# Banded attention: probabilities transposed on VectorE, and the first chunk's values woven into the second chunk's pairs

## What was changed

- VectorE's block transpose (32x32 blocks within the 128 x 512 tile) writes the turned probabilities to SBUF; TensorE's transposes and ScalarE's copies of them go.
- The normalised tokens are loaded in two copies shifted by 32 rows (`xs`) in place of overlapping windows of 64; a step of weighted values is eight 32-row matmuls of 512 columns that accumulate in four banks, four steps a chunk.
- Projections run four pairs ahead in both chunks (before: five in the first, two in the second), and run on over the chunks' border.
- The first chunk's weighted values and output matmuls stand between the second chunk's scores; three of the four late relative-logit blocks stand at the first chunk's start.
- The unit of four blocks is two of two blocks, so there are four units. The load of the later weights (`rest_in`) moves behind the late relative windows.

```diff
-UNITS = [(0, 4), (4, 2), (6, 2)]
-UNIT_BANKS = [(3, 4), (0, 1), (2, 3)]
+UNITS = [(0, 2), (2, 2), (4, 2), (6, 2)]
+UNIT_BANKS = [(3, 4), (5, 6), (0, 1), (2, 3)]
+MID_BANKS = [(5, 6), (5, 6), (0, 1), (2, 3)]
-AHEAD = (5, 2)
-STEP_BANKS = ((5, 0), (0, 5))
+AHEAD = 4
+STEP_BANKS = (0, 1, 2, 3)
...
+        xs = xw[:, 0:SHIFTS * BLK * E].rearrange("p (s k e) -> p s k e", s=SHIFTS, k=BLK)
+        turned_probs = pt[:].rearrange("p g (k h s t) -> p g k h s t", k=CB, h=2, s=SHIFTS)
...
-            def turn_probs(c, p):
...
-                for k in range(CB):
-                    mm = t.transpose(ps[:, TURN_BANKS.get(n, 7), k * P:(k + 1) * P], pr_bufs[n % 3][:, k].rearrange("p h w -> p (h w)"), ident[:])
-                mm.then_inc(pt_ps, 1)
...
-            def weigh_values(c, v):
...
-                for w in range(P // SUB):
-                    win = k * (P // SUB) + w
-                    for par in range(2):
-                        rows = slice(par * WIN, (par + 1) * WIN)
-                        mm = t.matmul(ps[:, STEP_BANKS[c][v % 2] + par, w * P:(w + 1) * P].rearrange("p (g t) -> p g t", t=SUB),
-                                      xwin[rows, c, win, :], pt[rows, half * 4:half * 4 + 4, win * SUB:(win + 1) * SUB],
-                                      start=True, stop=True)
+            def weigh_values(c, k):
+
+                n = c * CB + k
+                t.wait_ge(pt_ev, (c + 1) * NP_)
+                need(t, ze_ev, n)
+                need(t, zo_ev, n)
+                for shift in range(SHIFTS):
+                    for w in range(WINS):
+                        rows = slice(w * SUB, (w + 1) * SUB)
+                        mm = t.matmul(ps[:, STEP_BANKS[w], :].rearrange("p (g h t) -> p g h t", h=2, t=SUB),
+                                      xs[rows, shift, c * CB + k, :], turned_probs[rows, :, k, :, shift, :],
+                                      start=(shift == 0), stop=(shift == SHIFTS - 1))
                 mm.then_inc(pv_ps, 1)
...
-            def evac_probs(c, p):
-                a.wait_ge(pt_ps, c * NP_ + p + 1)
-                a.copy(pt[:, p, :], ps[:, TURN_BANKS.get(c * NP_ + p, 7), :]).then_inc(pt_ev, 1)
...
+            def turn_probs(c, p):
+
+                n = c * NP_ + p
+                d.wait_ge(norm_done, n + 1)
+                need(d, pv_ps, c * CB)
+                d.transpose(pt[:, p, :], pr_bufs[n % 3].rearrange("p k h w -> p (k h w)")).then_inc(pt_ev, 1)
...
+            scores(1, 0)
+            scores(1, 1)
...
+            weigh_values(0, 0)
+            scores(1, 2)
+            weigh_values(0, 1)
+            values_out(0, 0)
+            weigh_values(0, 2)
+            scores(1, 3)
+            weigh_values(0, 3)
+            values_out(0, 1)
...
+            proj(1, 4)
+            scores(1, 4)
+            proj(1, 5)
+            turn_in(0)
+            scores(1, 5)
+            values_out(0, 2, range(NP_))
...
```

VectorE's order in the second chunk:

```diff
...
+            add_relative(1, 5)
+            total(1, 4)
+            turn_probs(1, 3)
+            mix(0)
+            add_relative(1, 6)
+            total(1, 5)
+            turn_probs(1, 4)
+            log_sigmoid(0)
...
```

More of the change, by code:

```diff
@@ L29 @@
 WIN = SUB + 2 * HALO
-NW = CH // SUB
+WINS = P // SUB
+SHIFTS = WIN // SUB
 DELTAS = 2 * HALO + 1
@@ L279, in program @@
         kt_bufs = [kt[:, b] for b in range(2)] + [late[:, b * 2 * CK:(b + 1) * 2 * CK].rearrange("p (a t) -> p a t", a=2) for b in range(2)]
-        kt_bufs += [arena[:, spare_at:spare_at + 2 * CK].rearrange("p (a t) -> p a t", a=2)]
-        qt_bufs = [qt[:, b] for b in range(2)] + [late[:, 4 * CK:4 * CK + CH], fx[:, 1 + NT - CH:],
-                   arena[:, spare_at + 2 * CK:spare_at + 2 * CK + CH]]
+        qt_bufs = [qt[:, b] for b in range(2)] + [late[:, 4 * CK:4 * CK + CH], fx[:, 1 + NT - CH:]]
         x_loaded = [sem(f"x_loaded{half}") for half in range(2)]
@@ L331, in unit_rows, with step_view, step_banks @@
             return first, n, slice(first % CB, first % CB + n), slice(first * P, (first + n) * P)
[L334 to L340, removed]
+        def step_view(k, side):
+            return zh[:, :, k * P:(k + 1) * P].rearrange("p h (w t) -> p w h t", t=SUB)[:, 2 * side:2 * side + 2]
+        def step_banks(side):
+            first = STEP_BANKS[2 * side]
+            return ps[:, first:first + 2, :].rearrange("p w (h t) -> p w h t", t=SUB)
         ACT_BANK, DVE_BANKS, Z_BANKS, OUT_BANK = 4, (7, 0), (1, 2), 3
@@ L544, in _, with add_late_masks @@
             add_mask(3, 0)
[L545 to L561, removed]
+            def add_late_masks(half, first, last):
+                g.wait_ge(rm_in_late[half], 64)
+                for k in range(first, last):
+                    add_mask(k, half)
+            for n in range(NP_ - 1):
+                sub_max(n)
+                if n == 1:
+                    norm(0)
+                if n == 0:
+                    g.wait_ge(rm_in[2], 64)
+                    add_mask(1, 1)
+                if n == 1:
+                    add_mask(3, 1)
+                if n >= 2:
+                    norm(n - 1)
+                if n == NP_ - 3:
+                    add_late_masks(0, CB, CB + 1)
+                if n == NP_ - 2:
+                    add_late_masks(0, CB + 1, CB + 3)
+            sub_max(NP_ - 1)
+            norm(NP_ - 2)
+            add_late_masks(0, CB + 3, BLK)
+            norm(NP_ - 1)
+            sub_max(NP_)
+            add_late_masks(1, CB, CB + 1)
+            sub_max(NP_ + 1)
+            norm(NP_)
+            add_late_masks(1, CB + 1, CB + 2)
+            sub_max(NP_ + 2)
+            norm(NP_ + 1)
+            add_late_masks(1, CB + 2, BLK)
+            add_residual_bias()
+            sub_max(NP_ + 3)
+            norm(NP_ + 2)
+            prepare_weights()
+            for n in range(NP_ + 4, NC * NP_):
+                sub_max(n)
+                norm(n - 1)
+                if n == NP_ + 4:
                     g.wait_ge(rm_pool, CB + HALVES * CB)
@@ L575, in _ @@
             first_features(1)
-            turn_queries()
             rotation(2)
             first_features(2)
+            turn_queries()
+            rotation(3)
+            first_features(3)
             mask_queries(1)
@@ L777, in turn_mid @@
                     t.wait_ge(b_xh, first + k + 1)
-                    mm = t.transpose(ps[:, UNIT_BANKS[u][0], k * P:(k + 1) * P], xh[:, at.start + k, :], ident[:])
+                    mm = t.transpose(ps[:, MID_BANKS[u][0], k * P:(k + 1) * P], xh[:, at.start + k, :], ident[:])
                 mm.then_inc(b_tps, 1)
@@ L784, in project @@
                 t.wait_ge(f_gate, u + 1)
-                for side, signal, bank in ((1, b_kps, UNIT_BANKS[u][1]), (2, b_vps, UNIT_BANKS[u][0])):
+                for side, signal, bank in ((1, b_kps, MID_BANKS[u][1]), (2, b_vps, MID_BANKS[u][0])):
                     for k in range(n):
@@ L795, in turn_keys @@
                 for k in range(n):
-                    mm = t.transpose(ps[:, UNIT_BANKS[u][1], k * P:(k + 1) * P], kf[:, at.start + k, :], ident[:])
+                    mm = t.transpose(ps[:, MID_BANKS[u][1], k * P:(k + 1) * P], kf[:, at.start + k, :], ident[:])
                 mm.then_inc(b_kt, 1)
@@ new lines, in _ @@
+            relative(CB)
+            proj(0, AHEAD - 1)
+            relative(CB + 1)
+            for p in range(NP_):
+                if p == 0:
+                    t.wait_ge(r_ev, HALVES * CB + 2)
+                scores(0, p)
+                if p == FOLD_AT[0]:
+                    t.wait_ge(value_loaded, 16)
+                    t.wait_ge(r_ev, HALVES * CB + CB)
+                    value_weights(0)
+                proj((p + AHEAD) // NP_, (p + AHEAD) % NP_)
+                if p < 2:
+                    t.wait_ge(r_ev, HALVES * CB + 2 + p)
+                    relative(CB + 2 + p)
+                if p == FOLD_AT[1]:
+                    t.wait_ge(wvo_ev, 2)
+                    value_weights(1)
@@ new lines, in _ @@
+            scores(1, 0)
+            scores(1, 1)
+            t.wait_ge(win_in[0], 32)
+            t.wait_ge(wvo_ev, 4)
+            t.wait_ge(q_ev, NP_ + AHEAD)
+            t.wait_ge(k_ev, NP_ + AHEAD)
+            weigh_values(0, 0)
[6 more added lines that the diff above has]
+            values_out(0, 1)
+            t.wait_ge(ze_ev, CB)
+            t.wait_ge(zo_ev, CB)
@@ new lines, in _ @@
+            proj(1, 4)
[4 more added lines that the diff above has]
+            values_out(0, 2, range(NP_))
+            t.wait_ge(rest_loaded, 16)
+            gate_key(0)
+            proj(1, 6)
+            scores(1, 6)
+            value(0)
+            proj(1, 7)
+            scores(1, 7)
+            values_out(0, 2, range(NP_, H))
+            values_out(0, 3)
+            t.wait_ge(s_added, NC * NP_)
+            turn_mid(0)
+            t.wait_ge(win_in[1], 32)
@@ new lines, in _ @@
+            t.wait_ge(q_ev, NC * NP_)
+            t.wait_ge(k_ev, NC * NP_)
+            weigh_values(1, 0)
```

(199 more changed lines are left out.)

277 lines of the change are left out of this document (41 added, 236 removed).

## The computation

```python
def attn_a(x, ...):                    # 16 heads of 64, x is (2, 1024, 128), layer-normed
    q, k, v = (x @ W_q), (x @ W_k), (x @ W_v)      # to 16 heads
    content = einsum('bthd,bThd->bhtT', q + content_bias, k)
    relative = einsum('bthd,Ttd->bhtT', q + relative_bias, enc[idx] @ W_rel + b_rel)
    attn = (content + relative) / sqrt(1024)
    attn += -10000 * (|t - T| > 16)                # a band of 33 keys
    p = softmax(attn)
    return einsum('bhtT,bThd->bthd', p, v) @ W_o + b_o

x = x + attn_a(layernorm(x))
x = x + ffn(layernorm(x))        # sigmoid gate times squared relu, mixed with the row before
x = x + attn_b(layernorm(x))     # 16 heads of 8, all 1024 keys, num / denom of elu + 1
x = x + ffn(layernorm(x))
```

## Where the time went without the edit

| | before |
|---|---|
| time, median of 2 runs | 226.95 us (226.59 to 227.32) |
| the profiled execution's own time | 226.89 us |
| its span on the slowest core | 225.1 us |
| TensorE busy | 212.4 us, 94% |
| VectorE busy | 153.8 us, 68% |
| ScalarE busy | 134.4 us, 60% |
| GpSimd busy | 106.9 us, 47% |
| the chain that ended last | TensorE 60%, ScalarE 15%, VectorE 11%, GpSimd 4% |
| granted TensorE clock | 1.00 in every stretch |

### Profiler output for the unedited kernel

One profiled execution on the slowest core, in us unless ns is written; L12 is line 12 of the kernel. 1 busy time (PEld: TensorE's weight loads), 2 busy tenths in 40 slices (PEclk: granted clock), 3 DMA queues, 4 the chain that ended last, 5 costly groups with the idle time before them and its releaser, 6 DMA issues.

```text
span 225.1 us, 5016 instructions; the slowest of 8 cores (223.3 to 225.1 us)
## 1 busy us (share of the span) xinstructions
PE 212.4 (94%) x2004; PEld 145.0 (64%) x2007; DVE 153.8 (68%) x265; ACT 134.4 (60%) x226; POOL 106.9 (47%) x138
## 2 busy tenths in 40 slices
PE   7878999899999999999999997998999999999994
PEld 3564567786889976677799995953444444444553
DVE  6582569993421168889853636669999899899443
ACT  2315669567621138998643242438999799798440
POOL 4202129998268004464880920093997999020000
PEclk9999999999999999999999999999999999999999
DMA  6959699925999000000000000000051000000000
GB/s 119 281 168 243 143 272 296 212 41 192 210 211 145 3 0 3 0 3 0 4 0 3 0 0 3 1 0 3 23 150 41 0 3 0 0 3 0 3 1 23
DMA packets 12694, 15.77 MB, mean 70 GB/s; under 512 B 864, under 2 KB 9600, under 8 KB 12288
## 3 DMA queue, kind: packets, MB, share of 16 engines
q1 hardware_dynamic: 12672, 15.46, 28.6%
HBM read 12.49 MB, written 2.97 MB: 69 GB/s over the span
## 4 chain that ended last, share of the span: by engine, by line
PE 60%; ACT 15%; DVE 11%; issue 4%; POOL 4%; DMA 3%; SPq 1%; DVEq 0%; ACTq 0%
PE ps L729 13%; PE ps L978 7%; PE ps L719 6%; ACT arena L1225 6%; ACT arena L1230 6%; PE ps L939 5%; PE ps L666 5%; PE ps L662 5%; PE ps L683 4%; DMA x_tok<-in_x 3%; PE ps L631 3%; PE ps L697 2%; PE ps L985 2%; DVE sm L1352 1%; POOL sm L455 1%
## 5 line engine op out<-in xcount | busy, mean ns | idle before, releaser
L1553 DVE RECIPROCAL arena<-ps 128x257 f32<-128x257 f32 x32 | 54.5, 1753 | 4.0 <-PE ps L939 4.0
L978 PE MATMUL ps<-arena,pt 128*64 128x257 f32 x256 | 34.6, 392 | 0.0
L729 PE MATMUL ps<-wvo,arena 128*128 128x128 f32 x256 | 31.3, 278 | 0.2 <-issue 0.2
L455 POOL TENSOR_TENSOR sm<-sm,mx 128x512 f32<-128x512 f32 x16 | 16.7, 1047 | 30.8 <-DVE mx L1356 30.5
L729 PEld LDWEIGHTS ps<-wvo,arena 128*128 128x128 f32 x256 | 29.6, 192 | 1.2 <-issue 0.4
L1225 ACT ACTIVATE arena<-ps 128x771 f32<-128x771 f32 x32 | 26.0, 813 | 5.3 <-PE ps L939 5.3
L1230 ACT ACTIVATE arena<-arena 128x771 f32<-128x771 f32 x32 | 27.1, 846 | 0.8
L978 PEld LDWEIGHTS ps<-arena,pt 128*64 128x64 f32 x256 | 15.6, 136 | 15.0 <-issue 9.7
L1369 DVE COPY arena<-ps 128x512 f32<-128x512 f32 x16 | 10.9, 688 | 19.7 <-PE ps L719 19.7
L939 PE MATMUL ps<-xw,kbuf 32*128 32x257 f32 x256 | 22.9, 427 | 1.5 <-ACT arena L1225 1.4
L450 POOL TENSOR_TENSOR rm<-rm,mask 128x512 f32<-128x512 f32 x12 | 13.6, 1151 | 21.1 <-DMA rm<-relative 21.1
(11 more groups left out here) (188 smaller groups left out, 355.7 us busy)
## 6 DMA issues: line engine op xcount, KB each, us to landing
rm<-relative SPq DMA_DIRECT2D x12, 256.0 KB, 6.4
xw<-normalised SPq DMA_DIRECT2D x4, 512.0 KB, 11.1
relative<-fbuf SPq DMA_DIRECT2D x6, 264.0 KB, 2.5
rest_in<-in_rest SPq DMA_DIRECT2D x1, 1543.5 KB, 13.7
band<-in_band SPq DMA_DIRECT2D x1, 1028.0 KB, 9.5
xw<-rotated SPq DMA_DIRECT2D x8, 128.5 KB, 2.7
rm<-relative SPq DMA_DIRECT2D x8, 128.0 KB, 3.5
arena<-in_value SPq DMA_DIRECT2D x1, 1024.0 KB, 10.1
```

What stands on the lines that cost most here:

```text
L455: g.tensor_tensor(sm[:, n % 2], sm[:, n % 2], over_window, ALU.subtract).then_inc(sub_done, 1)
L729: mm = t.matmul(ps[:, Y_BANKS[c * 2 + k // 2], (k % 2) * P:(k % 2 + 1) * P], zh[:, h, k * P:(k + 1) * P], wvo[:, h, :], start=(h == 0), st ...
L978: mm = t.matmul(ps[h * D:(h + 1) * D, Z_BANKS[pair], 0:NQ], wf[:, quad % 2, r, jb].rearrange("p a d -> p (a d)"), r_buf[:, jb, r, :], star ...
L1553: d.reciprocal(r_buf[:, s % BLK, ACT_ROWS, :], ps[:, DVE_BANKS[s % 2], 0:NQ]).then_inc(r_dve, 1)
```

## Expected

TensorE was to stay the bound in the second chunk, only just ahead of VectorE. About 10 us less TensorE work, 3.5 us taken back for waits: 227 - 6.5 = 220.5 us, 8 in 10 between 214 and 228.

## Measured

The edit cost 8.6% of the run time.

| | before | after |
|---|---|---|
| time, median | 227.09 us (10 runs) | 246.89 us (11 runs, 245.11 to 247.60) |
| ratio to before, 95% interval | | 1.086, 1.0825 to 1.0895 |
| the profiled execution's own time | 226.89 us | 247.31 us |
| its span on the slowest core | 225.1 us | 245.5 us |
| mean granted TensorE clock, by core | 0.998 to 1.000 | 0.951 to 0.979 |

The change made the kernel 8.6% slower, 19.8 us by the medians. All of it lies before the second attention, which takes as long as it did. The page of the changed kernel: busy time by engine, then TensorE, VectorE and the granted clock in 40 slices of 6.1 us.

The account below looks back on a forecast made before the run.

Parts of the forecast that it names:

- What TensorE is spared: From 31 to 137 us, transposes and value steps together: TensorE loses about 10 us.
- 8 us for the transposes: Sixteen pairs' probabilities no longer transposed on TensorE; four transposes a pair hold the chain 0.44 to 0.59 us: 8 us less.
- 2 us for the value steps: Sixteen steps of weighted values, 17.4 us, become eight at an estimated 1.9 us, 15 us in all: 2 us less.
- What VectorE gets: One more 128 x 512 pass a pair, estimated at 0.68 us: 2.2 becomes 2.9 us a pair, 11 us more in all.
- My rival's premise: Transpose costs twice a pass or GpSimd slows it; VectorE at 3.6 us a pair paces both chunks: 232 us; slower 0.13.
- TensorE stays the bound, but only just: Second chunk: VectorE's 23 us of pairs, 5 of evacuations, 7 of the first unit against about 41 us of TensorE work.
- 3.5 us for all waits between engines: Taken back from TensorE's 10 us for waits between the engines, leaving 6.5 us of gain.

## Looking back

### Why the prediction was wrong

**The outcome and its main cause.** The kernel became 19.8 us slower (227.1 to 246.9 us, ratio 1.086, 1.0825 to 1.0895). The largest part shown by a run is the order of the queues in the second chunk's last four pairs: each pair's projection stands directly ahead of its own scores, so TensorE waits for ScalarE's copies, and steps of the first feed-forward unit between them tie the queues together. VectorE was idle for 16.2 us ahead of these four pairs' additions. With only the order on TensorE and ScalarE altered there, so that each projection goes one pair ahead and the unit's steps stand later, the same stretch had 2.1 us of such idle time and the kernel took 236.6 us, 10.3 us less. How that divides between projections and unit steps is open. The second part is GpSimd's masks for the second chunk, put between the first chunk's last subtractions, where the first one waits for a load until 54.5 us: with these masks left out, work and place together, the kernel took 241.7 us, 5.2 us less. With both it took 231.6 us, 15.3 us less. The remaining 4.3 us against the kernel before were not isolated; they are there when the first chunk's values start (61.3 against 56.5 us).

**What TensorE is spared: about right, in part by luck.** I counted 8 us for the transposes (4 x 16 matmuls gone), and 2 us for the value steps, at 1.9 us a step. No run times the first term by itself. A step at the full clock took 2.00 us, two old ones 2.18 us, so the second is about 1.4 us. But 1.9 us did not follow from the row that I took it from: four matmuls of 257 columns in 0.74 us, doubled for the columns and again for the two rounds, give 2.96 us, and by that the steps would have cost 6 us more and not 2 us less. That the estimate came out near the measured 2.00 us was luck.

A full-height matmul of 512 columns held the chain of the kernel before for 0.86 us at the least; eight one after another would take 6.9 us by that, an estimate, and the step of eight takes 2.00 us, 3.4 times less. The Trainium skill, "TensorE: Matmul & The Clock Gate", section "Why this matters for your kernels", says that four matmuls of 32 rows and 512 columns, each in its own row group, run at the same time, and that this measured 3.07 times as fast. The trace agrees and goes a little further.

**What VectorE gets: right in size.** I estimated the transpose at 0.68 us from neighbouring passes; it took 0.68 us. My rival's premise, that it takes twice a pass or is slowed by GpSimd, did not come true (sixteen took 0.66 to 0.71 us), though the time rose as it had it, and further: 246.9 against its 232 us.

**"TensorE stays the bound, but only just": the step that failed.** I compared sums of work per chunk, VectorE's against TensorE's, 30 against 30 us and 35 against 41 us, concluded that TensorE sets the time, and granted 3.5 us for all waits between engines. From 50 to 130 us TensorE was busy 59.5 us of 80 (before: 78.7) and VectorE 44.3: neither was the bound, and TensorE stood idle for 20.5 us there. Two things in the diff should have priced these waits. First, in the second chunk the new steps use the PSUM banks of the projections, so four pairs' projections wait until the first chunk's values are through, and then each sits ahead of its own scores; "four pairs ahead" holds for the other twelve. Second, a new step takes all 16 heads, so the last pair's whole way (addition, maximum, subtraction, exponential, sum, norm, transpose) lies bare ahead of it, where an old step of eight heads filled that time. With transposes and steps of the change put into the old order, the kernel took 242.4 us, 15.1 us more than before: the pairs' additions took 1.9 and 0.8 us longer from first to last, but the stretches from a chunk's last addition to its first step grew by 3.4 and 8.3 us, and TensorE stood still for 8.85 us behind the second chunk's last scores.

**Is it VectorE's load after all?** Partly. With the new operations in the old order VectorE was busy 9.7 of 10 us in the first chunk's pairs, yet the pairs themselves gave only 2.7 of the 15.1 us. VectorE also works through most of the stretch behind the second chunk's last addition, and no run separates its load there from the step's need of all heads. In the changed kernel a second transpose for each pair, 10.9 us more of VectorE, cost 5.8 us; if the load had set the pace throughout, it would have cost nearly all of them. So VectorE's time is not free in the changed kernel, but a second set of transposes costs about half its length, and 10.3 us came back with VectorE's work unchanged.

**The clock: not in the prediction at all.** I took the full clock of the kernel before for granted. The granted clock was 0.55 from 60 to 70 us, where TensorE stood idle for 7.9 us, and 0.83 from 90 to 130 us, a mean of stretches at 1.2 and at 2.4 GHz (read 2 us at a time it is 0.50 or 1.00 but for the changeovers). The first step took 3.80 us at the low clock, a later one 2.00 us at the full one. With idle matmuls in the gaps ahead of the first step and in the last four pairs, the clock stayed at 1.00 from 60 to 110 us and the kernel took 243.3 us, 3.6 us less. So a wait of this engine can be paid twice. The gain overlaps with that of removing the waits, and the two must not be added: with only the order of the last four pairs altered, the clock was 1.00 from 75 to 115 us without any idle matmuls. The Trainium skill, "TensorE: Matmul & The Clock Gate", section "What's actually happening", puts it as "the default state is throttled, and activity releases the throttle"; the stretches here agree, with 0.55 around the idle gap and 1.00 where it was filled.

### What to carry to other kernels

When work is moved off the fullest engine until two engines are nearly level, sums of busy time can miss the time by far, as here: walk the new queue orders pair by pair and ask, for each instruction, what the one ahead of it waits for. Two patterns cost most here: a producer placed directly ahead of its consumer with a copy by another engine between them (10.3 us, together with the unit's steps between the pairs), and work for a later chunk (the masks) placed in a queue ahead of work that the chain needs now (at most 5.2 us). A step that takes all pairs at once lays bare the last pair's whole way, so it needs other work beside it, or a split into halves as before.

### What the runs showed of the hardware that I had not expected

- VectorE's float32 block transpose of 128 x 512 from SBUF to SBUF takes as long as its other passes of that size: 0.66 to 0.71 us, mean 0.68 us, with GpSimd at work beside it.
- The same gap of TensorE can leave one core at the full clock and another at half. Without the late masks all eight cores waited 2.8 to 3.0 us ahead of the first step; on two it then took 2.06 and 2.08 us, on six 2.97 to 3.80 us. With both edits the gap was 1.9 to 3.0 us, and the step took 2.00 to 2.06 us on four cores, 2.84 to 3.43 us on the other four. With the gap filled by idle matmuls it took 2.00 us on all eight, and in the changed kernel, with gaps of 5.9 to 8.8 us, 3.38 to 3.80 us on all eight. Each is the one profiled execution of its kernel.
